# A fused attention and channel-mix kernel: one key maximum later, six weight loads earlier, two norms on ScalarE, one norm ahead of Ln

## What was changed

The maximum of |K| of chunk 5 moves from the third slot of V 5 to the first of K 7, and that of chunk 6 by two slots. The loads of the value weight's blocks 2 to 7 are issued ahead of the load of tile 11. Tiles 5 and 7 are normed by ScalarE, as scale and bias, with the bias made by a small VectorE operation. The mix's norm of tile 1 is placed ahead of the last Ln.

```diff
     def ln_stats(t):
         src = xt[x_slot(t)]
-        aggr_tok[t], rstd_tok[t] = stats_ops(src, t % 4, [x_tok[t]], None)
+        aggr_tok[t], rstd_tok[t] = stats_ops(src, t % 4, [x_tok[t]], xnorm_tok[t - 4] if t in (9, 11) else None)
 
     def ln_norm(t):
         src = xt[x_slot(t)]
         sl = t % 4
-        xnorm_tok[t] = P.op(
-            "vector", [rstd_tok[t], tr_pe.get(t - 2)],
...
+        if t in (5, 7):
+            nb = P.op("vector", [rstd_tok[t]], lambda e: e.scalar_tensor_tensor(
+                nbias[:, sl:sl + 1], mv[:, sl * 2:sl * 2 + 1], -1.0, rstd[:, sl:sl + 1],
+                op0=OP.mult, op1=OP.mult))
+            xnorm_tok[t] = P.op("scalar", [nb, tr_pe.get(t - 2)], lambda e: e.activation(
+                xn[:, (t % 2) * D:(t % 2 + 1) * D], src[:], AF.Identity,
+                bias=nbias[:, sl:sl + 1], scale=rstd[:, sl:sl + 1]))
+        else:
...
         cast_half(j, 1, ("scalar", "vector")[j % 2])
+    for j in range(2, 8):
+        load_w("wv", wv_h, j, vst[j - 2], None)
...
-        at_slot = {0: 9, 6: first[("K", 7)] + 2, 7: first[("V", 6)]}.get(c)
+        at_slot = {0: 9, 5: first[("K", 7)], 6: first[("K", 7)] + 4, 7: first[("V", 6)]}.get(c)
...
             for j in range(8):
-                load_w("wv", wv_h, j, kst[j] if j < 2 else vst[j - 2], w_cast["wk", j, 1] if j < 2 else None)
+                if j < 2:
+                    load_w("wv", wv_h, j, kst[j], w_cast["wk", j, 1])
...
         pre_tr(0)
+        norm_act(1)
         log_den(NB - 1)
         recip(NB - 1)
         pre_stat(2)
         scale(NB - 1, 0)
         scale(NB - 1, 1)
         first_prev()
-        norm_act(1)
```

More of the change, by code:

```diff
@@ L279, in ln_norm @@
         sl = t % 4
-        xnorm_tok[t] = P.op(
-            "vector", [rstd_tok[t], tr_pe.get(t - 2)],
-            lambda e: e.tensor_scalar(xn[:, (t % 2) * D:(t % 2 + 1) * D], src[:],
-                                      mv[:, sl * 2:sl * 2 + 1], rstd[:, sl:sl + 1],
-                                      op0=OP.subtract, op1=OP.mult))
+        if t in (5, 7):
[6 more added lines that the diff above has]
+        else:
+            xnorm_tok[t] = P.op(
+                "vector", [rstd_tok[t], tr_pe.get(t - 2)],
+                lambda e: e.tensor_scalar(xn[:, (t % 2) * D:(t % 2 + 1) * D], src[:],
+                                          mv[:, sl * 2:sl * 2 + 1], rstd[:, sl:sl + 1],
+                                          op0=OP.subtract, op1=OP.mult))
         norm_tok[t] = xnorm_tok[t]
```

## The program it belongs to

```python
q = (hidden_states @ Wq + bq).reshape(b, n, g, h)      # b 4, n 4096, d 1024, g 8 heads
k = (hidden_states @ Wk + bk).reshape(b, n, g, h)
v = (hidden_states @ Wv + bv).reshape(b, n, g, h)
scores = jnp.einsum('bngh,bmgh->bnmg', q, k) / scale
probs = jax.nn.softmax(scores, axis=-1)                # over the heads g
ctx = jnp.einsum('bnmg,bmgh->bngh', probs, v).reshape(b, n, d)
...
xr = mu_r * x + (1.0 - mu_r) * x_prev                  # x_prev: the row before
xk = mu_k * x + (1.0 - mu_k) * x_prev
r = jax.nn.sigmoid(jnp.einsum('btc,dc->btd', xr, W_r))
k_act = jnp.square(jax.nn.relu(jnp.einsum('btc,dc->btd', xk, W_k)))
out = r * jnp.einsum('btc,dc->btd', k_act, W_v)
...
x = x + attn(layernorm(x))
x = x + ffn(layernorm(x))
```

## Baseline

| what | value |
|---|---|
| time, median of 3 (lowest to highest) | 1134.53 us (1133.89 to 1134.77) |
| the profiled execution's own time | 1133.37 us |
| its span on the slowest core (all cores) | 1131.8 us (1128.4 to 1131.8) |
| TensorE matmul busy | 990.5 us (88%) |
| VectorE busy | 901.3 us (80%) |
| ScalarE busy | 840.3 us (74%) |
| matmul share of the chain that ended last | 61% |
| granted TensorE clock, 30 to 40 us and 40 to 50 us | 0.70 and 0.96 |
| DMA, 30 to 40 us and 50 to 60 us | 276 and 315 GB/s |

### One profiled run, no edit

One profiled execution on the slowest core, in us unless ns is written; L12 is line 12 of the kernel. 1 busy time (PEld: TensorE's weight loads), 2 busy tenths in 40 slices (PEclk: granted clock), 3 DMA queues, 4 the chain that ended last, 5 costly groups with the idle time before them and its releaser, 6 DMA issues.

```text
span 1131.8 us, 20333 instructions; the slowest of 8 cores (1128.4 to 1131.8 us)
## 1 busy us (share of the span) xinstructions
PE 990.5 (88%) x7277; PEld 670.4 (59%) x7322; DVE 901.3 (80%) x932; ACT 840.3 (74%) x1113; POOL 79.8 (7%) x144
## 2 busy tenths in 40 slices
PE   4899999999998888788887888878888878999998
PEld 2444444444466666676666666666676667656654
DVE  5614755556479999999999999999999998768754
ACT  2581132223389999999999999999999998764652
POOL 2200001011000000000000000000000110110000
PEclk9899999999999999999999999999999999999999
DMA  8862324451021323213213133321330556544421
GB/s 260 259 229 66 107 81 102 130 139 46 1 50 20 60 43 58 44 21 69 43 35 60 28 60 43 53 47 24 60 52 2 122 141 196 102 120 122 121 57 76
DMA packets 65364, 94.82 MB, mean 84 GB/s; under 512 B 46172, under 2 KB 46300, under 8 KB 64096
## 3 DMA queue, kind: packets, MB, share of 16 engines
q1 hardware_dynamic: 61904, 78.80, 26.1%
q0 software_dynamic: 3360, 14.70, 8.7%
HBM read 70.40 MB, written 36.73 MB: 95 GB/s over the span
## 4 chain that ended last, share of the span: by engine, by line
PE 61%; ACT 21%; issue 9%; DVE 6%; DMA 1%; SPq 1%; ACTq 0%; DVEq 0%; POOL 0%; POOLq 0%
PE ps L369 22%; PE ps L636 14%; ACT eg L650 10%; PE ps L721 9%; PE ps L965 5%; ACT den L700 5%; PE ps L930 5%; ACT rr L704 5%; PE ps L979 5%; DVE cx L752 2%; DVE d L664 1%; DMA xs<-x 1%; ACT cx L736 1%; PE ps L606 1%; DVE eg L710 1%
## 5 line engine op out<-in xcount | busy, mean ns | idle before, releaser
L650 ACT ACTIVATE eg<-ps 128x912 bf16<-128x912 f32 x576 | 508.5, 931 | 9.2 <-PE ps L636 8.1
L721 PE MATMUL ps<-eg,vN 128*128 128x228 bf16 x2304 | 313.4, 261 | 62.2 <-DVE eg L710 57.9
L636 PE MATMUL ps<-qsl,kT 128*128 128x228 bf16 x2304 | 319.0, 260 | 46.1 <-ACT eg L650 45.5
L710 DVE TENSOR_TENSOR eg<-eg,rr 128x3648 bf16<-128x3648 bf16 x144 | 295.6, 2053 | 7.1 <-ACT rr L704 5.6
L636 PEld LDWEIGHTS ps<-qsl,kT 128*128 128x128 bf16 x2304 | 193.2, 96 | 125.9 <-issue 103.1
L721 PEld LDWEIGHTS ps<-eg,vN 128*128 128x128 bf16 x2304 | 218.8, 97 | 81.7 <-issue 76.9
L664 DVE TENSOR_TENSOR d<-eg 128x1824 bf16<-128x1824 bf16 x142 | 156.3, 1101 | 0.0
L369 PE MATMUL ps<-xnT,wk 128*128 128x512 bf16 x469 | 108.5, 388 | 2.4 <-ACT xnT L312 1.3
L325 ACT ACTIVATE kT<-ps,cvecsb 128x512 bf16<-128x512 f32 x64 | 43.7, 687 | 77.4 <-PE ps L369 68.2
L369 PE MATMUL ps<-wv,xnT 128*128 128x512 bf16 x437 | 97.2, 379 | 2.4 <-ACT wv L232 1.9
L331 ACT ACTIVATE qst<-ps,cvecsb 128x512 bf16<-128x512 f32 (+1 forms) x40 | 23.6, 602 | 95.6 <-PE ps L369 79.5
(11 more groups left out here) (81 smaller groups left out, 807.7 us busy)
## 6 DMA issues: line engine op xcount, KB each, us to landing
xt<-x SPq DMA_DIRECT2D x26, 512.0 KB, 4.1
x<-x1d SPq DMA_DIRECT2D x17, 512.0 KB, 8.0
x1d<-x SPq DMA_DIRECT2D x9, 912.0 KB, 10.2
x1d<-cx POOLq DMA_DIRECT2D x18, 456.0 KB, 7.3
out<-x SPq DMA_DIRECT2D x15, 512.0 KB, 3.0
qd<-qst SPq DMA_DIRECT2D x5, 1024.0 KB, 4.3
kst<-wk SPq DMA_DIRECT2D x16, 256.0 KB, 13.7
kst<-wq SPq DMA_DIRECT2D x8, 512.0 KB, 17.1
```

Source lines behind the costliest of these rows:

```text
L636: r = e.matmul(ps[:, (g // 2) * 512 + (g % 2) * W:(g // 2) * 512 + (g % 2) * W + W], kT[:, k * D + g * 128:k * D + g * 128 + 128], qsl[sl ...
L650: e_act[n, hf] = P.op("scalar", [tok, free], lambda e: e.activation(dst, src, AF.Exp, scale=1.0 / 32.0))
L710: u_tok[q] = P.op("vector", [r_tok[b]], lambda e: e.tensor_tensor(dst, dst, ap(rr[b % 2], h * 2 * W, [[W, 2], [0, 8], [1, W]]), op=OP.mult))
L721: r = e.matmul(ps[:, o:o + W], vN[:, k * D + g * 128:k * D + g * 128 + 128], src[:, (n % 2) * GW + g * W:(n % 2) * GW + (g + 1) * W], star ...
```

## Forecast, written ahead of the run

Before the attention TensorE, its projections back to back, was taken as the bound, so only its waits cost time. Terms of -4.1 + 2.6 + 0 - 0.5 = -2.0 us gave 1132.5 us, range 1130.4 to 1135.0.

## On the chip

Change in run time: +0.15%.

| what | before | after |
|---|---|---|
| time, median of 18 runs each | 1135.07 us | 1136.92 us |
| ratio to the kernel before, 95% interval | | 1.0015 (1.0009 to 1.0022) |
| span of the profiled run, slowest core | 1131.8 us (core 0) | 1135.4 us (core 7) |
| span, mean of the eight cores | 1130.6 us | 1132.7 us |

Four of the runs before and three after were slow (1169 to 1215 us); the ratio leaves them out. The kernel became slower by about 1.7 us. Forecast was 1132.5 us, 2.0 us less than before.

What follows compares the result with a forecast made beforehand.

Steps and rivals of the forecast that it cites:

- the sum: All on TensorE's path: maximum -4.1, norms +2.6, weight loads 0, mix norm -0.5, together -2.0 us, handed on by the attention.
- the price of the moved maximum: At tiles 28 and 29: chunk 5's maximum moved to chunk 7's first slot ends TensorE's wait, gaining 4.1 us.
- The norms on ScalarE lose 2.6 us: At the start: norms and evictions of tiles 5 to 7 chain on ScalarE, projections start at 38.5 instead of 35.89.
- The weight loads change nothing, since the other delay hides the late tile 11: Tile 11 queues behind six loads; statistics move from 46.26 to about 54, tile 10's norm to 56.5, hidden; 0 us.
- the wait of 1.87 us ahead of V 0: Before the first value projection: the wait ends with a cast by a busy ScalarE, not a load, and stays.
- The mix norm ahead of Ln gains 0.5 us: Entering the mix: ScalarE has room for the 1.23 us norm before Ln; transposes come last, gaining about 0.5 us.
- The way to a slower end that was named: Late tile 11 stalls TensorE atop the ScalarE chain, slow clock follows: some 4 us more, about 1136.5; slower 0.12.

## Looking back

### Why the prediction was wrong

It foretold 2.0 us less and the kernel took 1.7 us more (ratio 1.0015, 1.0009 to 1.0022). The main cause is the pair of norms moved to ScalarE, with the six early weight loads lying ready behind it as a second delay of the same size. With both put back and the rest of the change kept, the kernel took 1131.28 us, ratio 0.997 (0.9959 to 0.9982); so the two cost 0.45% together, about 5 us, which is more than the moved maxima and the mix norm give. By the mean of the eight cores, 3.3 us of it lie ahead of the first value projection, where 2.6 were foretold, and 1.5 in the attention, where nothing was. Undoing one alone does not bring that back: with the norms back on VectorE the kernel took 1135.44 us (ratio 1.0003), since TensorE then waited for the late tile; with the loads back it took 1138.52 us (1.0038).

The term of the sum that failed most is the price of the moved maximum: 4.1 us foretold, 2.0 measured in its stretch (step 3). Behind it come the norms, 3.4 us in their stretch instead of 2.6, and the attention, +0.7 instead of nothing. In what follows K 5, Q 4 or V 0 is the key, query or value projection of that chunk, and the turn of a tile its transposes.

1. *The norms on ScalarE lose 2.6 us: right in mechanism, too small.* ScalarE was to evict tiles 4 to 7 and norm tiles 5 and 7 in one chain, and did: on core 7 TensorE waited 3.66 us for tile 5's norm and 2.45 us for tile 7's. On the mean of the eight cores it took 10.56 us from tile 4's turn to the first projection behind the chain, against 7.66: 2.9 us, near the forecast. The 40 matmuls from there to tile 8's turn took 11.25 us, against 10.74, and this 0.5 us the sum left out. They began at the lower clock before the change too; at full rate, 16 in 3.62 us, they would take 9.0. After the change they stayed there longer: the granted clock of core 7 from 40 to 50 us was 0.70, against 0.93 before, TensorE having been busy for 3.0 of the 10 us ahead, against 5.6. Together that is 3.4 us, 21.81 against 18.40; the kernels with the norms on VectorE had 17.31 to 18.94.

2. *A cost that was not in the sum: about 0.7 us in the attention.* From the first scores to the last sum the kernel took 639.27 us instead of 638.55, and 637.73 with norms and loads put back. Two things were found there. One is pauses of ScalarE. Its waits over this stretch, core 0 of the kernel after (engine, line and releaser, then the sum in us, how often, the longest):

```profile
ACT eg L661 <- issue: 1.8, 7, 0.3
```

and core 0 of the kernel before:

```profile
ACT eg L650 <- issue: 1.0, 4, 0.3
```

ScalarE pauses some 0.25 us where no wait is shown. In all 40 cores of the five kernels that norm the first tiles on VectorE there are 4 such pauses; in the 16 cores of the two that norm tiles 5 and 7 on ScalarE there are 6 or 7. On the eight cores after the change the last three of the slices that run in full took 0.25 to 0.29 us longer each than with the norms back on VectorE. The code of the attention is the same. What the pauses are was not tried.

The other is TensorE's clock at the end of the attention. Two cores of the kernel before, core 0 first (stretch, its length, TensorE's busy time and matmuls, granted clock, DMA share and GB/s):

```profile
940.00:945.00 5.00, 3.25 (x19) 0.69 0.01 3
```

and core 6:

```profile
940.00:945.00 5.00, 3.91 (x40) 1.00 0.09 14
```

Both waited 3.3 us for VectorE between 930 and 946 us, but only on core 0 the clock fell, and the attention took 639.37 us there and 637.58 on core 6. The clock fell so in five of the eight cores before the change and in five after it, so the +0.7 us goes with the pauses, some 0.8 us on every core. In the four kernels that have the maxima moved and the norms on VectorE it fell in 2 of 32 cores; with the early loads put back and the norms on ScalarE in 6 of 8. So the rest of the change seems to take this loss away and the norms to bring it back, but why a core's clock falls there was not tried.

3. *The maximum of chunk 5 gains 4.1 us: this step failed by half.* The figure, a wait of 2.45 us for tile 28's norm and slow matmuls behind it, came from one core, the one whose page was shown. In that core and one other the stretch from V 5 to tile 29's turn took 23.7 us; in the other six it took 20.6 to 21.1. After, all eight show 19.44. So the move is worth 4.2 us in two cores and 1.2 to 1.6 in six, 2.0 on the mean. In those six TensorE had lost the time earlier: the maximum of chunk 4 holds VectorE for 4.41 us in the same way, the evictions behind it come late, the short units of Q 4 wait for them, and the K units after them run slowly (15.3 to 16.6 us instead of 13.8; the granted clock from 230 to 240 us was 0.83 on core 7). A TensorE that is late already waits less at tile 28, 1.45 us on core 7, and there its clock did not fall again. The time alone would not settle this: the maxima of 5 and 6 moved alone gave 3.2 us, ratio 0.9972 (0.9961 to 0.9982), which does not exclude 4.1. With the maximum of chunk 4 moved too, the waits at Q 4 went and the kernel took 1128.67 us, ratio 0.9952 (0.9937 to 0.9966).

VectorE's part in this is its order: an instruction that waits for a turn by DMA holds up evictions that are ready. On core 7 before, the first unit of V 4 was done at about 217.1 us by TensorE's rows, but its eviction began at 222.50, behind a norm that had waited 5.39 us. The Trainium skill, "TensorE: Matmul & The Clock Gate", section "Architectural detail: the array is 16× 32×32, not 1× 128×128", states that the queues of ScalarE and VectorE are strict first-in, first-out. The trace agrees.

4. *The weight loads change nothing, since the other delay hides the late tile 11: right.* Its statistics began at 53.6 to 57.2 us (forecast about 54), and two of eight cores lost 0.26 and 0.46 us in the stretch behind it. Without the norms' delay the same load cost 3.0 us, 32.72 instead of 29.72. On core 7 the six weight loads, 3.1 MB, were issued from 38.41 us on and tile 11's behind them at 42.78; its statistics began at 57.15. The Trainium skill, "DMA: Bandwidth & Descriptors", section "Queues, rings and completion order", states that each DMA engine takes a ring's descriptors in order; the rows fit that. That the wait of 1.87 us ahead of V 0 would stay, being a cast on a busy ScalarE, was right too.

5. *The mix norm ahead of Ln gains 0.5 us: right.* From the last sum to the first unit of the mix the shortest time of any core went from 12.63 to 12.18 us. With norms and loads put back, seven of eight cores had 12.18 or 12.19. After the whole change the mean gained only 0.3, since the five cores whose clock fell at the end of the attention took 12.30 to 12.88.

6. *The sum.* By the stretches, +3.4 and +0.1 at the start, -2.0 at the maximum, +0.7 and -0.3 behind, with -0.4 and +0.6 in stretches whose code is the same, make +2.1 us for the mean core, and the time grew by 1.7 to 1.9. The way to a slower end that was named, the late tile 11 adding to the chain of the norms, had the right sign and the wrong reason: the two delays lay over each other.

Open: why the kernel with the norms on ScalarE and the loads in the old place was 2.6 us slower than the whole change. The trace shows 1.7 us of it between Q 4 and V 5, where a turn by DMA landed late, and not why it did. Open too: on which cores the clock falls at the end of the attention, and what the pauses of ScalarE are.

### What to carry to other kernels

Before a price is read from a trace, read the same stretch on every core: a wait that is 2.45 us on the core of the page can be 1.45 on the next, because that one lost the time at an earlier place for a like reason. Read the granted clock there too. When work moves to another engine, write down that engine's order around it, what it must finish first and what is handed over in between; its mean load says nothing. And when two parts of a change delay the same place, undoing one shows the other: undo both before judging either.

### What the runs showed of the hardware

- After a wait of 4.01 us TensorE ran 7 matmuls in 3.19 us, 0.46 us each, against 0.23 us at full rate (16 in 3.62); the granted clock from 60 to 65 us was 0.52. After waits of 0.26 us between short units, 64 matmuls took 15.49 us against 13.97 on the same core without these waits; the granted clock from 230 to 240 us was 0.83 against 1.00. The price of a wait on TensorE is thus more than its length.
- The same wait does not lower the clock on every core: with 3.3 us of waits between 930 and 946 us the granted clock from 940 to 945 us was 0.69 on one core and 1.00 on another, and the attention took 639.37 and 637.58 us.
- Two more instructions on ScalarE in the first 40 us went with 2 or 3 more pauses of about 0.25 us on that engine hundreds of microseconds later, alike in every core of the kernels that had them.
- The turns by DMA of tiles 20 and 21, 128 by 1024 elements each, took 4.4 to 7.0 us from their issue to the norm that waits for them, over the cores of all seven kernels profiled.
